# A DLRM tower with a compressed interaction network: layer 0 of the first chunk read from rows that TensorE spreads with 0/1 matrices

## What was changed

For chunk 0, layer 0 no longer reads `xall` and `xsh` from the scratch. Its 8 gathers report to two semaphores, one for each half. VectorE clears a [128, 512] tile and copies each group's rows into the group's own columns of it (`spread`). TensorE multiplies this tile with five 0/1 matrices (`picks`, an added input loaded at the start), which gives x and the four shifted tiles of layer 0 in PSUM; ScalarE copies x to `xall[0]`, and VectorE multiplies out of PSUM. VectorE makes the low part of the first square.

The other tiles of chunk 0 still come from the scratch, the four blocks in the order 1, 3, 0, 2, each as one transfer. Layers 1 and 2 of chunk 0 are made and used in new orders. GpSimd no longer gathers half of chunk 2 ahead of chunk 0: it gathers after chunk 0's low parts of layer 1, and later runs 1 gather ahead in place of 4. In all other chunks `take_square_low` and the staging of ids stand at other places in GpSimd's order. ScalarE stores half of chunk 1's rows. TensorE's warm-up no longer waits for the scratch: 6 matmuls in place of 4, and 2 in place of 3 behind layer 0.

```diff
@@ -64,9 +65,14 @@
 TAIL_USE = [5, 7, 6]
 
 
-FIRST_MADE = [0, 3, 2, 1, 4, 6, 7, 5]
-FIRST_USE = [2, 0, 3, 6, 1, 4, 5, 7]
-WARM_UP, KEEP_WARM = 4, 3
+
+FIRST_BLOCKS = [1, 3, 0, 2]
+FIRST_MADE = {1: [2, 3, 6, 7, 0, 1, 4, 5], 2: [3, 1, 0, 4, 2]}
+FIRST_USE = {1: [2, 6, 3, 7, 1, 0, 4, 5], 2: [3, 0, 1, 4, 2]}
+WARM_UP, KEEP_WARM = 6, 2
+
+
+LEAD = 1
 L0_PAIRS = 2
 RING = {"W": 4, "P": 3, "D": 2}
...
@@ -119,6 +125,9 @@
 def number(layer, c, g):
 
     k = kind_of(layer, g)
+    if starts_at_zero(c) and layer in (1, 2) and g in MADE[layer]:
+        in_turn = [h for h in FIRST_MADE[layer] if KIND[layer][h] == k]
...
@@ -195,6 +204,9 @@
         w0sq_sb = sb("w0sq_sb", [128, MAPS])
         w0sq_part = sb("w0sq_part", [128, MAPS])
         masks_sb = sb("masks_sb", [128, MASKS])
+
+
+        spread, pick = kept01[0], kept2[0][:, 0:PICKS]
         w0 = sb("w0", [128, BLOCK, MAPS])
...
@@ -249,6 +261,16 @@
         xps = banks[:, 5, :]
         dfull = banks[:, 6:8, :]
 
+
+        same_field = pick[:, 0:128]
+        FIRST_TILES = [dfull, banks[:, 3:5, :]]
+        FIRST_PICKS = [(xps, same_field)]
+        for g in range(L0_PAIRS):
+            for t in range(PAIR):
+                k = 128 + 4 * (g * PAIR + t)
+                FIRST_PICKS.append((FIRST_TILES[g][:, t, :], pick[:, k:k + 128]))
+        FIRST_PICKED = {"x": 1, 0: 1 + PAIR, 1: 1 + 2 * PAIR}
+
         HID1_BANKS = [[0, 3, 5, 1], [6, 7, 4, 2]]
...
@@ -356,13 +383,12 @@
 
             def feed_first():
 
-                sp.wait_ge(gather_done[0], 16 * PER_GROUP)
+                for h in range(2):
+                    sp.wait_ge(first_gathered[h], 16 * PER_GROUP // 2)
                 for j in range(GROUPS // 2):
                     store_group(sp, 0, 0, j)
                 sp.wait_ge(scratch_written[0], 16 * GROUPS)
-                load_tiles(0, 0, 0, PAIR, first_pair_loaded)
-                load_tiles(0, 0, PAIR, PAIR, xsh_loaded[0][0])
-                for b in range(1, BLOCKS):
+                for b in FIRST_BLOCKS:
                     load_tiles(0, 0, b * BLOCK, BLOCK, xsh_loaded[0][b])
...
@@ -370,12 +396,12 @@
                 def block_free(b):
                     if not first:
 
-                        g = last_made(2, b)
+                        g = last_made(2, b, c - 2)
                         sp.wait_ge(made[KIND[2][g]], number(2, c - 2, g) + 1)
 
+                sp.wait_ge(gather_done[s], 16 * PER_GROUP * (turn if s == 0 else turn + 1))
                 block_free(0)
-                sp.wait_ge(gather_done[s], 16 * PER_GROUP * (turn + 1))
...
@@ -452,42 +478,55 @@
 
                 def gather_two(first, count):
                     for n in range(first, first + count if two_ahead else first):
-                        gather(a, n)
-
-                def gather_three(first, count):
-                    for n in range(first, first + count if three_ahead else first):
-                        gather(b, n)
-
-                early = 0 if starts_at_zero(c) else 1
+                        gather(a, n, gather_done[a])
+
+                if starts_at_zero(c):
+                    for g in [g for g in FIRST_MADE[1] if KIND[1][g] == "P"]:
+                        take_low(1, c, s, g)
+                    pool.wait_ge(rows_ready, 3)
+                    pool.wait_ge(first_spread, 2)
+                    free_buffer(0, 0)
+                    stage_rows(2, 0)
+                    rows_there()
+                    gather_two(0, 2)
+                    take_square_low(1)
+                    gather_two(2, 2)
+                    take_low(2, c, s, 1)
+                    gather_two(4, 1)
+                    take_low(2, c, s, 4)
+                    gather_two(5, 3)
+                    free_buffer(1, 0)
+                    stage_rows(3, 1)
+                    return
+
+                begun = 0 if isinstance(c, int) and c == 1 else LEAD
                 take_low(1, c, s, 0)
+                if not begun:
+                    rows_there()
                 take_low(1, c, s, 3)
-                gather_two(half, early)
+                gather_two(begun, 2 - begun)
                 take_low(1, c, s, 4)
                 take_low(1, c, s, 7)
-                gather_two(half + early, half - early)
+                gather_two(2, 3)
+                if not is_last(c):
+                    take_square_low(c + 1)
+                gather_two(5, 3)
                 if three_ahead:
                     free_buffer(b, next_turn)
                     stage_rows(c + 3, b)
-                if not is_last(c):
-                    take_square_low(c + 1)
+                take_low(2, c, s, 1)
                 if three_ahead:
                     rows_there()
-                gather_three(0, 3)
-                take_low(2, c, s, 1)
-                gather_three(3, 1)
+                    for n in range(LEAD):
+                        gather(b, n, gather_done[b])
                 take_low(2, c, s, 4)
 
-            for s in range(2):
-                pool.wait_ge(rows_ready, s + 1)
-                for n in range(PER_GROUP):
-                    gather(s, n)
-            take_square_low(0)
-            pool.wait_ge(rows_ready, 3)
-            free_buffer(0, 0)
-            stage_rows(2, 0)
-            rows_there()
-            for n in range(half):
-                gather(0, n)
+            pool.wait_ge(rows_ready, 1)
+            for n in range(PER_GROUP):
+                gather(0, n, first_gathered[n // half])
+            pool.wait_ge(rows_ready, 2)
+            for n in range(PER_GROUP):
+                gather(1, n, gather_done[1])
             for c in range(UNROLL):
                 chunk(c, c, c // 2, (c + 1) // 2)
             with pool.Fori(1, CHUNKS // UNROLL - 1) as i:
...
@@ -514,11 +553,10 @@
             act.wait_ge(weights_staged, 2 * 16)
             for n in (1, 2):
                 nc.scalar.copy(wh[n][:, :, :], wraw[n]).then_inc(high_weights, 1)
-            act.wait_ge(gather_done[0], 16 * PER_GROUP)
+            for h in range(2):
+                act.wait_ge(first_gathered[h], 16 * PER_GROUP // 2)
             for j in range(GROUPS // 2, GROUPS):
                 store_group(act, 0, 0, j)
-            act.wait_ge(scratch_written[0], 16 * GROUPS)
-            act.dma_start(xall[0][:, :], every_field[0]).then_inc(xall_loaded[0], 16)
             act.wait_ge(bias_loaded, 3 * 16)
 
...
@@ -606,14 +643,21 @@
                     g = MADE[2][-1]
                     act.wait_ge(made[KIND[2][g]], number(2, c - 1, g) + 1)
                     round_top("dense")
-                for g in (0, 3, 1, 4) if first else (0, 1, 3, 4, 5):
-                    take_high(1, c, s, g)
-                if not last:
-                    copy_x(c + 1, b, next_turn)
-                take_high(1, c, s, 7)
                 if first:
-                    take_high(1, c, s, 5)
-                if not first:
+                    take_high(1, c, s, 3)
+                    take_high(1, c, s, 7)
+                    act.wait_ge(gather_done[1], 16 * PER_GROUP)
+                    for j in range(GROUPS // 2, GROUPS):
+                        store_group(act, 1, 1, j)
+                    for g in (0, 1, 4, 5):
+                        take_high(1, c, s, g)
+                    copy_x(1, 1, 0)
+                else:
+                    for g in (0, 1, 3, 4, 5):
+                        take_high(1, c, s, g)
+                    if not last:
+                        copy_x(c + 1, b, next_turn)
+                    take_high(1, c, s, 7)
                     take_high(2, c - 1, s - 1, 6)
                 if last:
 
@@ -627,21 +671,27 @@
                 else:
                     square(c + 1, b, next_turn)
                 pass_on1(c)
-                take_high(2, c, s, 0)
-                keep1(c, a)
-                take_high(2, c, s, 1)
+                if first:
+                    take_high(2, c, s, 1)
+                    take_high(2, c, s, 0)
+                    keep1(c, a)
+                else:
+                    take_high(2, c, s, 0)
+                    keep1(c, a)
+                    take_high(2, c, s, 1)
                 if not first:
                     after_layer2(c - 1, b)
-                take_high(2, c, s, 2)
+                take_high(2, c, s, 4 if first else 2)
                 if last:
                     round_top("wt2")
                 else:
                     pass_on0(c + 1)
-                take_high(2, c, s, 4)
+                take_high(2, c, s, 2 if first else 4)
                 if not last:
                     keep0(c + 1, b)
 
-            copy_x(0, 0, 0)
+            act.wait_ge(first_picked, FIRST_PICKED["x"])
+            nc.scalar.copy(xall[0][:, :], xps).then_inc(xall_loaded[0], 16)
             square(0, 0, 0)
             pass_on0(0)
...
@@ -760,9 +811,14 @@
                 nc.vector.tensor_tensor(hid1_low[n][m], hid1_full[:, b % FULL_RING, :],
                                         hid1_high[n][m], ALU.subtract).then_inc(hid1_ready, 1)
 
```

(135 more changed lines are left out.)

11 lines of the change are left out of this document (5 added, 6 removed).

## The computation

```python
e = jnp.stack([tbl_f[ids[:, f]] for f in range(32)], axis=1)        # (1024, 32, 16)
x0, h, xs = e, e, []
for i in range(3):                                                   # W0: (128, 32*32), W1, W2: (128, 32*64)
    z = (x0[:, :, None, :] * h[:, None, :, :]).reshape(B, F * G, E)
    y = relu(einsum('oc,bce->boe', W[i], z) + b[i][None, :, None])
    x_keep, h = (y[:, :64], y[:, 64:]) if i != 2 else (y, y)
    xs.append(x_keep)
z = jnp.sum(jnp.concatenate(xs, axis=1), axis=2)                     # (1024, 256)
h = relu(concatenate([z, dense_ctx], axis=1) @ W_top1 + b_top1)
h = relu(h @ W_top2 + b_top2)
y = h @ W_top3                                                       # (1024, 1)
```

## The kernel as it stood

| | |
|---|---|
| median of 3 runs | 953.27 us (953.13 to 954.62) |
| the profiled execution, its own time | 954.04 us |
| its span | 952.2 us |
| PE busy | 925.1 us, 97% |
| DVE (VectorE) busy | 894.2 us, 94% |
| POOL (GpSimd) busy | 746.6 us, 78% |
| ACT (ScalarE) busy | 587.8 us, 62% |
| PE's share of the chain that ended last | 94% |
| DMA | 153.37 MB, mean 161 GB/s |

### One profiled run, no edit

The page is one execution under the profiler, slowest core; times in us unless marked ns, Lnnn a source line. Parts: engine busy times, 40 slices in busy tenths (PEclk is TensorE's granted clock), DMA queues, the critical chain, the costliest instruction groups (busy, mean ns, idle before and its releaser), DMA issues.

```text
span 952.2 us, 12000 instructions
## 1 busy us (share of the span) xinstructions
PE 925.1 (97%) x3166; PEld 596.0 (63%) x3166; DVE 894.2 (94%) x826; ACT 587.8 (62%) x708; POOL 746.6 (78%) x514
## 2 busy tenths in 40 slices
PE   2889999999999999999999999999999999999999
PEld 1456666666666666666666666666666666666665
DVE  1799999999999999999999999999999999999981
ACT  2466666656666666666665666666566666666654
POOL 6888888888888889888889888888888888865520
PEclk9999999999999999999999999999999999999999
DMA  6845543454455345445534543554445345434000
GB/s 205 324 153 191 195 170 136 181 190 148 158 195 184 132 171 189 156 146 195 192 132 163 189 178 129 191 195 145 151 185 192 126 178 195 169 136 174 1 1 0
DMA packets 44846, 153.37 MB, mean 161 GB/s; under 512 B 10039, under 2 KB 23095, under 8 KB 28568
## 3 DMA queue, kind: packets, MB, share of 16 engines
q1 hardware_dynamic: 34600, 147.97, 41.5%
q0 software_dynamic: 8192, 2.11, 2.8%
q10 hardware_dynamic: 2032, 3.02, 0.9%
HBM read 148.87 MB, written 4.20 MB: 161 GB/s over the span
## 4 chain that ended last, share of the span: by engine, by line
PE 94%; POOL 2%; DMA 1%; DVE 1%; issue 1%; ACT 0%; SPq 0%; ACTq 0%; POOLq 0%
PE banks L860 79%; PE banks L870 11%; POOL gathered L420 1%; PE banks L947 1%; PE banks L884 1%; DMA xsh<-x_scratch 1%; PE banks L876 1%; DVE pfull L716 0%; PE banks L955 0%; PE banks L886 0%; POOL plow L431 0%; DMA base_sb<-in_field_base 0%; DMA gathered<-in_tables,rows_now 0%; DVE whole L716 0%; DMA x_scratch<-gathered 0%
## 5 line engine op out<-in xcount | busy, mean ns | idle before, releaser
L431 POOL TENSOR_TENSOR plow<-pfull,phigh 128x1024 fp32r<-128x1024 f32 x192 | 456.2, 2392 | 99.3 <-ACT phigh L548 98.4
L860 PE MATMUL banks<-whole,w_whole 128*128 128x512 f32 x640 | 296.4, 594 | 2.5 <-DVE whole L716 2.5
L420 POOL DMA_INDIRECT gathered<-in_tables,rows_now x256 | 244.9, 957 | 67.7 <-issue 58.4
L548 ACT CAST phigh<-pfull 128x1024 fp32r<-128x1024 f32 x192 | 201.2, 1048 | 95.9 <-DVE pfull L716 94.1
L548 ACT CAST dhigh<-banks 128x1024 fp32r<-128x1024 f32 x160 | 162.3, 1014 | 144.2 <-DVE banks L716 143.3
L716 DVE TENSOR_TENSOR pfull<-xsh,banks 128x1024 f32<-128x1024 f32 x192 | 232.6, 1212 | 0.6 <-DVE w_low L815 0.6
L716 DVE TENSOR_TENSOR banks<-xsh,banks 128x1024 f32<-128x1024 f32 x160 | 195.9, 1225 | 10.4 <-ACT banks L525 9.2
L725 DVE TENSOR_TENSOR dlow<-banks,dhigh 128x1024 fp32r<-128x1024 f32 x160 | 194.8, 1218 | 1.1 <-ACT dhigh L548 1.1
L716 DVE TENSOR_TENSOR whole<-xsh,banks 128x1024 f32<-128x1024 f32 x160 | 194.0, 1213 | 0.0
L860 PE MATMUL banks<-phigh,w_high 128*128 128x512 f32 x384 | 191.1, 498 | 1.3 <-POOL plow L431 1.3
L860 PEld LDWEIGHTS banks<-whole,w_whole 128*128 128x128 f32 x640 | 121.0, 189 | 106.7 <-issue 95.3
(11 more groups left out here) (60 smaller groups left out, 590.2 us busy)
## 6 DMA issues: line engine op xcount, KB each, us to landing
xsh<-x_scratch SPq DMA_DIRECT2D x127, 1024.0 KB, 6.5
xall<-x_scratch SPq DMA_DIRECT2D x31, 256.0 KB, 3.0
gathered<-in_tables,rows_now POOLq DMA_INDIRECT x256, 3.4
x_scratch<-gathered SPq DMA_DIRECT2D x126, 32.0 KB, 1.5
xsh<-x_scratch SPq DMA_DIRECT2D x2, 512.0 KB, 5.6
wt_sb<-in_wt SPq DMA_DIRECT2D x2, 512.0 KB
pfull<-in_w_split ACTq DMA_DIRECT2D x1, 768.0 KB, 4.8
pfull<-in_w_split ACTq DMA_DIRECT2D x1, 640.0 KB, 5.9
```

What stands on the lines that cost most here:

```text
L420: pool.indirect_dma_start(out=gathered[s][:, n * EMBED:(n + 1) * EMBED], out_offset=None, in_=tables, in_offset=bass.IndirectOffsetOnAxis( ...
L431: nc.gpsimd.tensor_tensor(plow[k][:, :, :], pfull[:, k, :, :], phigh[k][:, :, :], ALU.subtract).then_inc(low["P"], 1)
L548: nc.scalar.copy((phigh if kind == "P" else dhigh)[k][:, :, :], full).then_inc(high[kind], 1)
L860: last = nc.tensor.matmul(y, w, z, start=start and m == 0, stop=stop and m == len(terms) - 1)
```

## Measured

About level: a run takes 0.34% less time than it did.

The changed kernel takes 950.21 us (median of 7 runs, 950.02 to 950.85), the kernel before 953.27 us beside it (7 runs, 953.01 to 954.62). The ratio is 0.9966 (95% interval 0.9954 to 0.9977), a gain of 3.1 us. The profiled execution has a span of 948.6 us against 952.2 before.

What follows compares the result with a forecast made beforehand. The prediction took TensorE, busy all 29.00 us of a steady 29 us window, as the bound, so only the head could give time: 953.3 - 7.5 + 1.8, about 947.6 us, with 944.8 to 951.2 for 8 times in 10.

Steps and rivals of the forecast that it cites:

- The lead of 7.5 us: Head, chunk 0: the time gained there, 7.5 us, taken off 953.3 in the sum.
- Layer 1 would begin 6.5 us earlier: Chunk 0 on VectorE: layer 1 starts at about 23.5 us in place of 29.99, 6.5 us earlier.
- the 2.5 us for each: Head, TensorE: five picks of half the columns, two passes each, should take about 2.5 us.
- about 18: Head, chunk 0: the picks put x and the first tiles at about 18 us.
- put at 4 us: Chunk 0, layer 0: from x and the first tiles at about 18 us to layer 0 at about 22.
- the 1.5 of the forecast: Chunk 0: from layer 0 at about 22 us to the start of layer 1 at about 23.5.
- the first tiles' return from the scratch: Kernel before, head: the first tiles were said to come back from the scratch at 25.04 us.
- Layer 2 would begin some 7 us earlier: Chunk 0: with the better order of pairs, layer 2 begins some 7 us earlier than its 48.70.
- The steady period would stay: Steady part: GpSimd's order changes little with TensorE busy 29.00 us of a 29 us window, so the period stays.
- The way in which the time was to end slower: Every chunk: GpSimd, one gather ahead, delivers late; 0.2 us in each of 31 uses up the gain; slower, chance 0.05.
- GpSimd gives back 1.8 us and then keeps up: Chunks 0 and 1: GpSimd gathers chunk 2 inside chunk 0, TensorE waits for low parts; 1.8 us back, no loss afterwards.
- GpSimd's low part at 57.04: GpSimd's low parts, at 57.04 us before, should come only about 5 us earlier, with TensorE waiting for them in chunk 1.

## Looking back

### Why the prediction was right in direction and too large in size

The forecast was 947.6 us, a gain of 5.7; measured were 950.21 and a gain of 3.1.

**The main cause of the gain, measured.** The picks take layer 0 of the first chunk off the round trip through the scratch, and GpSimd's new order lets its low parts follow at once: VectorE begins layer 1 at 25.03 us in place of 29.99, GpSimd its first low part at 28.55 in place of 32.37. From the start of layer 1 to the last matmul of layer 0 of chunk 2 the changed kernel needs 1.45 us more than before (52.73 for 51.28), and 4.96 - 1.45 = 3.5 us is what stays to the end. Neither part gave a gain alone. With the picks and GpSimd's old order the kernel took 954.50 us beside 954.02 of the kernel before (ratio 1.0006, 0.9997 to 1.0015); with all new orders and no picks 960.03 beside 954.64 (1.0051), though that kernel also began layer 1 1.40 us later than the kernel before. Only together do they give 0.9966. The picks with all orders of before weren't run. The forecast had GpSimd's new order as a cost alone.

**The lead of 7.5 us.** The forecast was 953.3 - 7.5 + 1.8: a lead of 7.5 us out of chunk 0, and 1.8 us given back. The lead was the larger miss. At the last matmul of layer 0 of chunk 1 it was 6.01 us, so the term was 1.5 us too large. Half a us of that has no working behind it, as the forecast's own steps end at some 7.

**Layer 1 would begin 6.5 us earlier.** It began 4.96 earlier. The picks took 4.88 us for two halves, as the 2.5 us for each said, and x was there at 18.04, as the "about 18" said. The step that failed is the next one, layer 0 itself, put at 4 us: the products ran from 18.32 to 20.68, TensorE's contractions from 19.69 to 23.59, and layer 0 was done at 23.6 and not at 22. ScalarE's and VectorE's handover then took the 1.4 us to 25.03, near the 1.5 of the forecast. The forecast also read the first tiles' return from the scratch wrongly: 25.04 us is that of the second pair of tiles, and VectorE's first product had begun at 21.67.

**Layer 2 would begin some 7 us earlier.** It began 6.21 earlier, at 42.49, so 1.25 us came on top of the 4.96. The forecast gave this to the better order of pairs. TensorE's clock is at least as near a reason. In the kernel before TensorE stopped for 2.50 us ahead of layer 1, then ran at a granted clock of 0.63 and 0.52 from 34 to 38 us, and a piece of work that takes 2.41 us at full clock took 3.96 there, with no other stop until 50.19 us. In the changed kernel the stop was 1.10 us and the clock stayed at 1.00. The shorter stop may itself come from the new order; no run separates the two.

**The steady period would stay.** It did: from chunk 3 to chunk 31 the kernel before needs 773.10 us (108.87 to 881.97) and the changed one 772.99. The way in which the time was to end slower, a loss in every chunk from one gather ahead in place of four, didn't show.

**GpSimd gives back 1.8 us and then keeps up.** This is the other term that was mis-sized. Between the last matmul of layer 0 of chunk 1 and that of chunk 2 TensorE's lead falls from 6.01 to 3.51 us, so 2.5 us are given back. GpSimd's low part at 57.04 did come earlier, by 7.55 us and not 5; but three gathers stand between it and the next ones, and pair 4 of chunk 1 comes only 3.16 us earlier (62.94 for 66.10). Nor is GpSimd alone. TensorE stops for VectorE (1.65, 0.96 and 0.39 us) and for GpSimd (0.55, 0.15 and 0.47), 4.17 us in place of 2.60. When VectorE's last low part of layer 2 was put behind the first product of chunk 1, its stops went and GpSimd's grew to 1.06 and 1.01 us, for a net 0.3 to 0.5 us. When GpSimd was relieved of five gathers at that place (three left out, two put off), VectorE's stop grew from 0.39 to 0.80 us and 0.7 to 1.1 us were won, but were lost again a chunk later. With both, 1.6 to 1.9 us came back at chunk 2 and 0.79 were left at chunk 3. So until about 65 us TensorE runs at the pace of both producers. It isn't TensorE's early arrival that makes the stretch long: with the new orders and no picks TensorE began the last matmul of layer 0 of chunk 1 at 50.35 us, no earlier than before (50.19), and the stretch to chunk 2 took the same 33.58 us, against 31.08 before. The 2.5 us are a price of the new orders, as the forecast had said of GpSimd's gathers inside chunk 0; what part the orders of pairs have in it stays open. TensorE has no further idle time until the last layers, so nothing of it is won back, and the lead of 3.5 us stays to the end.

The sum by the traces is 6.0 - 2.5 = 3.5 us where the forecast had 7.5 - 1.8 = 5.7. Both terms erred to the same side, and the range still held the time, with 1.0 us to spare. The two profiled executions differ by 3.6 us (954.04 and 950.43), the medians by 3.1, as the profiled execution of before was 0.8 us above its median.

A wait that looked like the cause was hardly one. VectorE idles 1.72 us at 68.87 for chunk 2's tiles. When chunk 2's stores waited for five of its eight gathers alone (three eighths of its rows left out), the tiles came earlier, the wait vanished and VectorE ran ahead, but TensorE's distance from the last matmul of layer 0 of chunk 1 to that of chunk 2 stayed at 33.58 us. TensorE had passed its last named stop at 65.39. The late rows cost it about 0.2 us by another way: ScalarE waited 2.86 us for chunk 2's x, and the high and low parts behind that came late.

GpSimd's share is dear because each gather in this stretch holds the engine itself for 0.94 to 0.99 us, with 0.30 us to the next. The Trainium skill, page "DMA: Bandwidth & Descriptors", section "SWDGE vs HWDGE vs iDMA", says that for such transfers software on GpSimd's cores computes the descriptors. The trace agrees, in that the gather stands on GpSimd's timeline and its low parts wait behind it.

### What to carry to other kernels

When a pipeline's start is shortened, follow the lead landmark by landmark on the engine that sets the end; what counts is the lead at its last stop, and the waits of the other engines after that cost little or nothing. A head start is worth what the slowest producer can follow: here the earlier data gave nothing until GpSimd was free to follow. Before a loss is put down to the head start, look for it in a run without one: here it was there as well. An idle stretch of a helper engine ahead of the first chunk is a good place for its later work only as long as the first chunk doesn't need that engine there.

### What the runs showed of the hardware that was not expected

**A slightly longer loop.** The four kernels in which chunk 2's stores wait for five of its eight gathers alone take 773.92 us each from the last matmul of layer 0 of chunk 3 to that of chunk 31 (105.08 to 879.00 in one), the others 772.99 to 773.33, the kernel before 773.10 and the changed one 772.99. That is 0.03 us in each chunk and 0.9 us in all, although TensorE's instructions in the loop are the same. The edit puts a small tile ahead of others in the memory, changes a term in a wait of SyncE and leaves some of chunk 2's rows out. Which of them does it wasn't tried.

**TensorE's clock after a stop.** In the first of these kernels, which has no other edit, TensorE had been idle for 1.85 us when it went on at 48.22. Its windows of 2 us (window, length, busy us of PE, PEld, DVE, ACT, POOL, granted clock, DMA share, GB/s), and below them one of the changed kernel:

```profile
48.00:50.00 2.00, 1.78 (x7) 1.42 (x8) 1.40 (x2) 1.96 (x3) 1.83 (x3) 0.86 0.60 164
50.00:52.00 2.00, 2.00 (x6) 1.60 (x5) 0.90 (x1) 1.72 (x3) 1.84 (x2) 0.50 0.34 78
52.00:54.00 2.00, 2.00 (x8) 1.57 (x7) 2.00 (x3) 0.52 (x1) 1.70 (x2) 0.79 0.20 47
```

```profile
50.00:52.00 2.00, 1.45 (x8) 0.83 (x6) 0.77 (x1) 1.85 (x3) 1.90 (x1) 1.00 0.29 88
```

The granted clock fell to 0.50, which is 1.2 GHz, in one and stayed at 1.00 in the other, where the stop had lasted 1.65 us. It cost nothing by the last matmul of layer 0 of chunk 2, as the slower matmuls took the place of the stops of 0.55 and most of 0.96 us behind them. The Trainium skill, page "TensorE: Matmul & The Clock Gate", section "What's actually happening", says that the reduced rate is the default and that activity lifts it. The rows agree with the second half: in the kernel before TensorE was busy in every us from 34 to 40, and the clock was 0.63, then 0.52, then 1.00 in the three windows of 2 us. That the reduced rate is the default no run here shows.

**A gather beside VectorE's work.** A gather that holds GpSimd for 0.94 us took 2.52 us at 14.05 in the changed kernel, where VectorE was making the low part of the weights (14.00 to 15.76) and then copying the gathered rows (to 16.59). In the kernel with all new orders and no picks chunk 0's last gather met the same work and took 2.46 us in place of 0.94, which put the stores of chunk 0 off by 1.53 us.
